# Two thirds of the routing before the expert stage, the last shared chunk behind the expert blocks, and GpSimd sums in the tail

## What was changed

The routing is split. For 12 of the 16 tiles it moves into the last attention steps (`s` is the step): transposes through one PSUM bank `psZ`, copies on ScalarE, logits, choice, slots and a first table of 17 blocks. For the last 4 tiles it stays in the expert stage, between the shared jobs, with a second table. Experts get fixed regions in DRAM, block addresses are read from a table, and padding is written for the eight ends only. Six shared jobs stay before the blocks and the last chunk's two go behind them. In the tail GpSimd adds X1 + Y and forms the difference GELU - Y for tiles 0 to 11, and VectorE then needs one operation for each of these in place of two.

```diff
+ROOM = 6 * (3 * P + 2) + 3 * D
+GROUPS = [[0, 1, 2, 3], [TB, TB + 1, TB + 2, TB + 3], [4, 5, TB + 4, TB + 5], [6, 7, TB + 6, TB + 7]]
+ORDER = [t for g in GROUPS for t in g]
+NA = 12
+NB1 = -(-(2 * NA * P - E * (P - 1)) // P)
+NB2 = NBK - NB1
...
+        def tensor_turn(pe, bk, g, k):
+            for i, t in enumerate(GROUPS[g]):
+                mm = pe.transpose(bk[:, i * P:(i + 1) * P], X1[:, t, k * P:(k + 1) * P], ident[:, :])
+            mm.then_inc(m_turn, 1)
...
+        def tensor_logits(pe, bk, part):
+            for k in range(KD):
+                for g in ((0, 1, 2), (3,))[part]:
+                    mm = pe.matmul(halves(bk[32 * g:32 * g + 32, :]), wt32[:, k, :], columns(g, k), start=k == 0, stop=k == KD - 1)
+            mm.then_inc(m_pe, 1)
...
+        def scalar_columns(act, bk, g, k):
+            act.wait_ge(m_turn, 2 * g + k + 1)
+            act.copy(columns(g, k), halves(bk)).then_inc(m_copy, 1)
...
+        def scalar_raise(act, part):
+            act.wait_ge(m_route, SHIFTED[part])
+            ts = slice(LO[part], LO[part] + NO[part])
+            act.activation(L[:, ts, :], L[:, ts, :], ACT.Exp, scale=0.5).then_inc(m_act, 1)
...
+        def vector_choose(dve, chain, part):
+            n = NO[part]
+            ts = slice(LO[part], LO[part] + n)
+            dve.wait_ge(m_act, RAISED[part])
+            chain(dve.tensor_reduce(R1[:, ts], L[:, ts, :], AX_X, ALU.add), True)
+            chain(dve.reciprocal(R1[:, ts], R1[:, ts]), True)
+            chain(dve.tensor_tensor(L[:, ts, :], L[:, ts, :], per_token(R1[:, ts], n), ALU.mult), True)
+            for k in range(2):
+                chain(dve.tensor_reduce(top_s[:, k, ts], L[:, ts, :], AX_X, ALU.max), True)
+                chain(dve.tensor_tensor(EQ[:, ts, :], L[:, ts, :], per_token(top_s[:, k, ts], n), ALU.is_equal), True)
+                chain(dve.tensor_tensor(EQ[:, ts, :], EQ[:, ts, :], per_expert(first_w[:, :], n), ALU.mult), True)
+                chain(dve.tensor_reduce(best[:, ts], EQ[:, ts, :], AX_X, ALU.max), True)
+                chain(dve.tensor_tensor(MM[:, k, ts, :], EQ[:, ts, :], per_token(best[:, ts], n), ALU.is_equal), True)
+                if k == 0:
+                    chain(dve.scalar_tensor_tensor(out=L[:, ts, :], in0=MM[:, 0, ts, :], scalar=-2.0, in1=L[:, ts, :],
+                                                   op0=ALU.mult, op1=ALU.add), True)
+            dve.tensor_tensor(MS[:, ts, :], MM[:, 0, ts, :], MM[:, 1, ts, :], ALU.add).then_inc(m_route, 1)
...
+        def vector_first_table(dve, chain):
+            m = NB1
+            dve.wait_ge(m_con, CONSTANTS)
+            chain(dve.tensor_scalar(cum[:, :], cA[0:1, :], -float(P - 1), None, ALU.add), True)
...
+                        if s == 3:
+                            pe.wait_ge(m_route, GUIDES)
+                            pe.wait_ge(s_early, 1)
+                            tensor_turn(pe, psZ, 0, 0)
+                        if s == 4:
+                            pe.wait_ge(m_copy, 3)
+                            tensor_turn(pe, psZ, 1, 1)
+                        if s == 6:
...
+                        if s == 3:
+                            pe.wait_ge(m_copy, 1)
+                            tensor_turn(pe, psZ, 0, 1)
+                        if s == 4:
+                            pe.wait_ge(m_copy, 4)
+                            tensor_turn(pe, psZ, 2, 0)
+                        if s == 5:
+                            pe.wait_ge(m_copy, 6)
+                            tensor_logits(pe, psZ, 0)
                         if s == 0:
...
+                        if s == 2:
+                            pe.wait_ge(z_dve, 4)
+                            pe.wait_ge(w_loaded, 16 * N_W)
+                            tensor_guides(pe, psZ)
+                        if s == 3:
+                            pe.wait_ge(m_copy, 2)
+                            pe.wait_ge(s_early, 2)
+                            tensor_turn(pe, psZ, 1, 0)
+                        if s == 4:
+                            pe.wait_ge(m_copy, 5)
+                            tensor_turn(pe, psZ, 2, 1)
+                        if s == 8:
+                            tensor_total(pe, psZ, 0)
+                        if s == 9:
+                            tensor_place(pe, psZ, 0)
...
+                        if s == 3:
+                            scalar_columns(act, psZ, 0, 0)
+                        if s == 4:
+                            scalar_columns(act, psZ, 1, 1)
...
+                        if s == 3:
+                            scalar_columns(act, psZ, 0, 1)
+                        if s == 4:
+                            scalar_columns(act, psZ, 2, 0)
...
+                        if s == 3:
+                            scalar_columns(act, psZ, 1, 0)
+                        if s == 4:
+                            scalar_columns(act, psZ, 2, 1)
+                        if s == 5:
+                            scalar_logits(act, psZ, 0)
+                        if s == 7:
+                            scalar_raise(act, 0)
...
                         for t in range(b * TB, b * TB + TB - 2):
-                            pool.tensor_tensor(X1[:, t, :], X[:, t, :], CB[:, b, :], ALU.add)
+                            ins = pool.tensor_tensor(X1[:, t, :], X[:, t, :], CB[:, b, :], ALU.add)
+                        ins.then_inc(s_early, 1)
...
+                        if s == 6:
+                            vector_read(dve, chain_m, psZ, 0)
+                        if s == 7:
+                            vector_choose(dve, chain_m, 0)
+                        if s == 8:
+                            vector_total(dve, psZ, 0)
+                    vector_slots(dve, chain_m, psZ, 0)
+                    vector_first_table(dve, chain_m)
+                    vector_weights(dve, chain_m, 0)
...
                 NS_ = SM // P
-                JOBS = [(c, m) for c in range(NC_) for m in range(NS_)]
+                CHUNKS = [0, 2, 1, 3]
+                JOBS = [(c, m) for c in CHUNKS for m in range(NS_)]
                 NJ = len(JOBS)
+                NF = NJ - NS_
...
+                    sp.wait_ge(m_route, TABLE[0])
+                    sp.wait_ge(s_g[0], 16 * NA // 2)
+                    sp.wait_ge(s_g[1], 16 * NA // 2)
+                    sp.wait_ge(s_g[2], 16 * NA)
                     for b in range(NBK):
+                        if b == RING:
+                            sp.wait_ge(m_route, TABLE[1])
+                            sp.wait_ge(s_pz, 2)
+                            for e in range(E):
+                                row = sp.value_load(PSI[0:1, e:e + 1], min_val=0, max_val=E * CAP - P)
+                                sp.dma_start(XS[bass.ds(row, P), :], PZ[:, :]).then_inc(s_pad, 16)
+                        if b == NB1:
+                            sp.wait_ge(s_g[3], 16 * 2 * (NT - NA))
+                            sp.wait_ge(s_pad, 16 * E)
                         if b >= RING:
                             sp.wait_ge(bt_done, b - RING + 1)
                             sp.wait_ge(s_ib, b - RING + 1)
-                        sp.dma_start(XB[b % RING][:, :, :], xv[b]).then_inc(s_xb[b % RING], 16)
-                    for i in range(RING):
-                        sp.wait_ge(s_ys[i], 16 * SUB * len(range(i, NBK, RING)))
+                        row = sp.value_load(STI[0:1, b:b + 1], min_val=0, max_val=E * CAP - P)
+                        sp.dma_start(XB[b % RING][:, 0, :], XS[bass.ds(row, P), :]).then_inc(s_xb[trio(b)], 16)
+                    for i in range(RING // TRIO):
...
+                    pool.wait_ge(m_con, HOMES)
+                    pool.wait_ge(m_route, SLOTS_KNOWN[0])
+                    for b in range(B):
+                        for a, t in enumerate(ORDER[:NA]):
+                            if t // TB == b:
+                                scatter(AI[:, t, :], 0, a).then_inc(s_g[b], 16)
+                    pool.memset(PZ[:, 0:D], 0.0).then_inc(s_pz, 1)
...
+                        for a, t in enumerate(ORDER[:NA]):
+                            if t // TB == b:
+                                scatter(AI[:, t, :], 1, a).then_inc(s_g[2], 16)
+                    pool.wait_ge(m_con, HOMES_B)
+                    pool.wait_ge(m_act, COPIED)
+                    pool.wait_ge(m_route, SLOTS_KNOWN[1])
+                    for a in range(NA, NT):
+                        scatter(AI[:, ORDER[a], :], 0, a).then_inc(s_g[3], 16)
+                        scatter(SIB[:, a - NA, :], 1, a).then_inc(s_g[3], 16)
                     for b in range(NBK):
...
+                    def token_plus_result(c):
+                        for t in range(TT * c, TT * c + TT):
+                            pool.wait_ge(s_yc, 2 * TT * c + TT + t % TT + 1)
+                            pool.tensor_tensor(X1[:, t, :], X1[:, t, :], Y[:, t, :], ALU.add).then_inc(s_both, 1)
+                    def difference(c):
+                        for t in range(TT * c, TT * c + TT):
```

(191 more changed lines are left out.)

517 lines of the change are left out of this document (263 added, 254 removed).

## What the kernel has to compute

```python
x = x + attn(cond(x, ...), ...)
x = x + ffn(moe(x, cond_64, ...), w_router, w_block)

def moe(x, g, ...):                       # (4, 512, 256), 8 experts, top 2, M = 128
    logits = (x @ wt.T + repeat(g @ wg.T)) / 2
    scores = softmax(logits)
    topk_w, topk_idx = top_k(scores, 2)
    topk_w = topk_w / (topk_w.sum(-1) + 1e-20)
    gp = leaky(einsum('th,ehm->etm', x, w_gate))
    up = einsum('th,ehm->etm', x, w_up)
    y_all = einsum('etm,emh->eth', gp * up, w_down)
    y = (y_all of the two chosen experts * topk_w).sum(1)
    return y + leaky(x @ sw_gate) * (x @ sw_up) @ sw_down     # shared part

def ffn(x, w_router, w_block):
    top_idx = top_k(x @ w_router, three quarters of the tokens)
    return x with the chosen tokens replaced by gelu(x[top_idx] @ w_block)
```

## Where the time went without the edit

| what | us |
|---|---|
| measured, median of 3 (lowest, highest) | 389.43 (384.81, 390.26) |
| the profiled execution's own time; its span | 390.09; 388.4 |
| VectorE, TensorE, ScalarE, GpSimd busy in the span | 212.8, 302.9, 135.4, 150.2 |
| last instruction of the attention stage (GpSimd) to first TensorE instruction of the expert stage | 188.3 to 193.2 |
| start of the 32 scatters; last one issued | 219.1; 260.0 |
| one shared job on TensorE, from gate to next gate (225.98 to 231.14) | 5.16 |
| one expert block on TensorE (326.80 minus 325.17) | 1.63 |
| all loads of expert results issued; VectorE starts in the tail; last VectorE instruction ends | 338.3; 341.5; 385.1 |

### Profiler output for the unedited kernel

One profiled execution on the slowest core, in us unless ns is written; L12 is line 12 of the kernel. 1 busy time (PEld: TensorE's weight loads), 2 busy tenths in 40 slices (PEclk: granted clock), 3 DMA queues, 4 the chain that ended last, 5 costly groups with the idle time before them and its releaser, 6 DMA issues.

```text
span 388.4 us, 5791 instructions
## 1 busy us (share of the span) xinstructions
PE 302.9 (78%) x1625; PEld 208.7 (54%) x1625; DVE 212.8 (55%) x800; ACT 135.4 (35%) x428; POOL 150.2 (39%) x242
## 2 busy tenths in 40 slices
PE   0899999979998969768259299967999999136860
PEld 0366766556764725444054165646888888034750
DVE  4345454333621465577225755553776555079996
ACT  1166677552011363635021000002555555125420
POOL 1339989760030003262400377750566666300000
PEclk9999999999998685788669789996999999759995
DMA  6959930000079100000000032224555541290014
GB/s 164 257 140 292 296 108 3 0 3 0 2 208 294 28 0 0 0 2 1 29 23 1 27 108 102 103 95 124 146 159 165 159 150 63 80 362 2 1 51 167
DMA packets 36074, 38.02 MB, mean 98 GB/s; under 512 B 5182, under 2 KB 31679, under 8 KB 36034
## 3 DMA queue, kind: packets, MB, share of 16 engines
q1 hardware_dynamic: 31650, 29.04, 25.7%
q0 software_dynamic: 3408, 8.43, 6.2%
q10 hardware_dynamic: 976, 0.08, 0.2%
HBM read 21.88 MB, written 16.57 MB: 99 GB/s over the span
## 4 chain that ended last, share of the span: by engine, by line
PE 20%; DVE 10%; POOL 9%; issue 6%; DMA 5%; SPq 0%; ACT 0%; POOLq 0%; DVEq 0%
PE psU L2458 9%; POOL XS L2346 4%; PE psY L2476 4%; POOL XS L2354 4%; DMA XY<-YS 3%; PE psG L2448 2%; DVE GT L2750 2%; DVE X L2766 2%; DVE Y L2779 2%; DVE X L2771 2%; DVE GT L2746 1%; PE psY L2468 1%; PE psG L2382 1%; PE psU L2382 1%; POOL YS L2362 1%
## 5 line engine op out<-in xcount | busy, mean ns | idle before, releaser
L2362 POOL DMA_INDIRECT YS<-XY,IB x39 | 38.4, 985 | 36.5 <-DVE IB L2713 20.2
L2458 PE MATMUL psU<-WGU,XT 128*128 x156 | 42.2, 395 | 0.1
L2565 ACT COPY XT<-psG 128x256 f32<-128x256 f32 x39 | 14.7, 377 | 58.4 <-PE psG L2448 58.3
L1190 POOL TENSOR_SCALAR UU<-UU,rs 128x257 f32<-128x257 f32 x32 | 30.0, 936 | 0.0
L2458 PEld LDWEIGHTS psU<-WGU,XT 128*128 128x128 f32 x156 | 28.0, 200 | 2.8 <-issue 0.5
L1355 ACT ACTIVATE UU<-UU,nm 128x129 f32<-128x129 f32 x64 | 28.4, 452 | 0.7 <-DVE nm L1464 0.7
L1464 DVE CUSTOM_DVE_ANT_0 UU<-psS,BI 128x129 f32<-128x129 f32 x64 | 19.1, 355 | 17.2 <-PE psS L1243 17.2
L2346 POOL DMA_INDIRECT XS<-AI,SI x16 | 15.7, 979 | 30.2 <-DVE SI L2671 25.6
L1189 POOL TENSOR_SCALAR UU<-UU,rs 128x129 f32<-128x129 f32 x32 | 19.7, 616 | 16.4 <-DVE rs L1474 16.3
L867 POOL TENSOR_TENSOR AI<-X,CB 128x256 f32<-128x256 f32 x12 | 8.3, 725 | 39.9 <-DVE CB L1012 39.9
L2476 PE MATMUL psY<-WD,HT 128*128 x78 | 23.4, 384 | 0.0
(11 more groups left out here) (318 smaller groups left out, 701.6 us busy)
## 6 DMA issues: line engine op xcount, KB each, us to landing
XS<-PZ SPq DMA_DIRECT2D x1, 5011.5 KB, 19.4
XY<-XS SPq DMA_DIRECT2D x39, 128.5 KB, 2.2
YR<-YS SPq DMA_DIRECT2D x2, 1028.0 KB, 6.7
BI<-in_bias SPq DMA_DIRECT2D x4, 512.0 KB, 9.7
X<-in_x SPq DMA_DIRECT2D x2, 768.0 KB, 10.7
out_dram<-X SPq DMA_DIRECT2D x3, 512.0 KB, 2.9
WGU<-YS SPq DMA_DIRECT2D x1, 1028.0 KB, 10.3
XY<-YS SPq DMA_DIRECT2D x1, 1028.0 KB, 12.4
```

The lines of the kernel that those rows point to most:

```text
L1190: pool.tensor_scalar(U[:, he, W1:WU], U[:, he, W1:WU], rs[:, d, 2 * he + 1:2 * he + 2], None, ALU.mult).then_inc(n_done, 1)
L2362: pool.indirect_dma_start(YS[:, :], bass.IndirectOffsetOnAxis(ap=IB[:, b, n:n + 1], axis=0), YB[i][:, n, :], None, bounds_check=2 * NTOK - ...
L2458: mm = pe.matmul(psU[b % 2][:, n * D:(n + 1) * D], XT[b % 2][:, k, n * P:(n + 1) * P], WGU[:, k, bass.ds(which[b], 1), :].rearrange("p a m ...
```

## On the chip

Change in run time: +5.1%.

The changed kernel takes 409.73 us (median of 10 runs, 402.55 to 413.02), the kernel before 388.45 us (median of 10, 383.5 to 390.31). The ratio is 1.0507, 95% interval 1.0414 to 1.06: slower by 5%, the way that was forecast, where 2% had been forecast; 409.73 us lies inside the stated range of 380 to 411. Executions of one kernel differ by up to 2.6%, and TensorE's granted clock with them, so the ratio is taken over the faster ones of each kernel alone, while the two profiled executions (390.09 and 410.03 us), whose stages the table compares, are both among the slower ones.

A forecast was written before the change was run, and what follows sets the result against it. The prediction took the attention steps as one chain through in-order engines, and VectorE as busy for 42.15 of the tail's 46.9 us. Its sum was 389.4 - 22 (expert stage) + 29 (attention) + 1 (tail) = 397 us, range 380 to 411.

The forecast's parts named there:

- The prediction's rival: Attention steps: slack for most inserted work, growth 14 us only, time about 381 us; faster by over 2% got 0.2.
- The sum of that stretch: Attention steps, with the slots, table and weights at their end: inserted work was to cost 29 us.
- the two holds in it: Step 3: ScalarE's exponentials held about 3.4 us; TensorE waiting for GpSimd's early tokens, about 6 us with the transposes.
- the other transposes and the logits: Attention steps: the remaining inserted transposes and logits were to cost 7 us.
- the routing's choice, slots and tables: Attention: choice on VectorE 4 us; slots, table and weights at the end 5 us.
- the exponentials' holds: Attention: exponentials held behind scores and transposes in step 3, about 3.4 us, behind scores and copy in step 4, 4 us.
- 22 us saved: Expert stage: two routing waits, two jobs, some transposes and logits leave, less what the second routing gives back.
- part: Expert stage: second routing's choice and table, about 10 us of VectorE between jobs, give back part of the saving.
- The late jobs: Two shared jobs, 5.16 us each, fit into the gap before VectorE starts in the tail and cost little there.
- twelve operations less: Tail: twelve VectorE operations of 0.41 us go, saving 4.9 us.
- the late chunk: Tail: the late chunk's copy and products come to VectorE, adding 3 us.
- VectorE held while GpSimd adds: Tail: 24 GpSimd operations of about 0.7 us hold VectorE at times, adding 3 us.

## Review

### Why the prediction was right in its direction and wrong in its size

The main cause of the 5% is the part of the routing that was put between the attention steps. It lengthened them from 36.6 to 70.8 us, 34.2 us, while the expert stage became 19.1 us shorter; the tail added 3.0, the rest 1.9. Changing nothing but the order in which GpSimd and ScalarE take their work in these steps (both orders mended, below) made the kernel 394.24 us (ratio 1.0239 to the kernel before) instead of 409.73 (1.0507), about 10 us by the ratios. In its profile the steps were 51.8 us long, 17.4 us shorter than the 69.2 of a second profile of the change's order (of the run that took back the tail's sums alone). So about half of the 34.2 us is the routing's own work and latency, and half is the place of its operations in the engines' queues. With the whole routing of twelve tiles left behind the steps, steps and routing took 66.3 us, where they took 70.8 and 69.2 as the change placed it: its place between the steps hid nothing.

- **The mechanism in the attention, right.** The prediction followed the in-order queues and named the chain: the exponentials wait for a copy that waits for transposes that come after the scores, and TensorE waits for token tiles that GpSimd makes too late. The profile shows it: 1.66 us on TensorE behind the exponentials, in steps 3 and 4, and a wait of 5.62 us for GpSimd. With GpSimd's order changed alone the kernel took 400.45 us and the steps 61.9; with ScalarE's alone it took 404.04 us, which the time does not tell from the changed kernel, and the steps 64.6. The prediction's rival, that slack in the steps takes most of the work and they grow by 14 us only (its sum gives 382 us, not 381), is ruled out by the 34.2.
- **The size in the attention, wrong; the term that failed.** The sum of that stretch was 29 us; it measured 34.2, or 35.3 counted from the old end of the stage. By TensorE's rows the steps themselves grew by 24 us, where 20 had been set down: step 3, from its scores to the next, by 12.5 us, where the two holds in it had been priced at 3.4 and 6 us, step 4 by 5.4, where 4 had been set down, and the way from there to the last product of the steps by 5.8; 7 us for the other transposes and the logits belong to all three. Behind the last product the routing's choice, slots and tables took 10.2 us, where 9 had been set down. Each hold had been priced by its own length at the durations of the profile before, and the exponentials' holds too high (3.4 and 4 us, where TensorE stood 1.66 each). What was missing is the clock. From the first early token tile to the last product of the steps TensorE's granted clock was 0.76 before the change and 0.63 after it, and in the middle steps 0.60, close to the 1.2 GHz level (0.50). Step 4's eight transposes took 2.10 us there, 1.68 us in the kernel before, and 1.04 us where both orders were mended and the clock was 1.00. From the scores of step 3 to the end of the last scores, the same 83 matmuls kept TensorE busy for 19.68 us as changed (18.27 in the second profile) and 12.14 us with both orders mended; the idle time in that window fell by 9.0 us, the length of the three waits. The Trainium skill, "TensorE: Matmul & The Clock Gate", section "HAM oscillation — how this bites in real kernels", describes a matmul kernel whose TensorE waits for a load in every turn of its loop, falls back to the lower level each time and pays for the change of level in every turn. The windows here agree with it (0.60 with the waits, 1.00 without these), though 24 idle transposes in the longest wait brought the attention to 68.4 us only, where the two profiles without them have 69.2 and 70.8, so which of the waits sets the clock is open.
- **What is left of the attention.** With both orders mended the stretch is still 15.2 us longer than before the change. Of these, 10.2 lie behind the last product of the steps (from 190.12 to the end, 14.3 us, where the kernel before took 4.1): VectorE's choice, slots and tables, one after the other.
- **The expert stage, right in kind, a little high.** 22 us saved were forecast, 19.1 measured. The waits for the routing and for the last scatter are gone and two jobs left. Less came back because VectorE's second table stands ahead of the last shared job's product, a wait of 6.31 us on TensorE, and 2.27 us follow ahead of the first block: 8.6 us. The prediction allowed for this as "part"; its terms add to 27.8 us without it, so 5.8 had been set down.
- **The late jobs, right.** The two shared jobs behind the blocks fit into the gap: VectorE's first operation in the tail waits for the load of the expert results, not for them, and the stretch from first block to tail grew by 0.8 us, which had been left out.
- **The tail, right in kind, too small.** Net +1 was forecast (twelve operations less, 4.9 us; the late chunk 3; VectorE held while GpSimd adds 3), +3.0 measured. VectorE's operations with two inputs in SBUF were stretched while GpSimd added: combining 12.9 to 17.0 us, comparisons 5.5 to 7.0, the four late products by 0.9 (415 to 632 ns each), in all 6.5 us where 3 had been set down, more than the 4.9 us of twelve operations saved. With the tail's sums taken back alone the tail was 48.9 us long instead of 49.7 to 50.8 and the combining operations were back at 476 ns, though the kernel's time (405.71 us) does not resolve that. The Trainium skill, "SBUF — State Buffer", section "Who interferes with whom", says that a VectorE instruction with two SBUF inputs contends with a GpSimd instruction that reads SBUF. The trace agrees: these grew from 476 to 648 ns on average in one of the combining groups.

The errors have one sign: about 6 us in the attention and just ahead of it, 3 in the expert stage, 2 in the tail, 1 in the blocks, 12 us in all between the 8 forecast and the 20 that the profiles differ by.

### What to carry to other kernels

Work inserted into a pipeline of in-order engines is not free where the engines are idle: look in each queue for what stands behind the inserted operation and what that operation itself waits for, and put it behind the step's own work. Price the waits not only by their length but also by the clock at which TensorE goes on after them, from rows of the same operation at either level. Before giving sums to GpSimd, look at what VectorE does at the same time: here its operations with two inputs in SBUF went from 476 to between 568 and 648 ns beside them, and the saved operations must outweigh the stretch of all the others.

### What the runs showed of the hardware that was not expected

Removing TensorE's wait of 5.62 us for GpSimd alone made the attention steps 7.3 us shorter, removing the two waits of 1.66 us for ScalarE alone 4.6, and removing all three 17.4 us. The idle time in the middle steps did add (5.6, 3.3 and 9.0 us less); the matmuls' busy time did not (0.9, 1.5 and 6.1 us less). From the third group of token transposes to the last scores the granted clock was 0.60 with all the waits, 0.69 and 0.61 with one kind gone, and 1.00 with both gone.

A change of stage costs time that the profile puts down to no wait for another engine. From VectorE's last operation ahead of the expert stage (223.6) to TensorE's first matmul in it (230.9) passed 7.3 us. In the kernel before, GpSimd's last operation and the first matmul lay 4.9 us apart, but TensorE then stopped for another 3.5 us after its first three transposes (193.2 to 197.6), so the change of stage cost no less there.
